# Another order on every engine from a list schedule that holds back fresh TensorE tasks, and scales in two buffers

## The chip, the core and the metric

The kernel runs on one core of one Trainium2 chip. The time is the device time of one execution in microseconds. Before the change the median of three runs is 1036.8 us (1035.57 to 1039.3).

## The reference

One transformer layer with adaptive layer norm, on x of 1024 rows by 512 columns, all in 32-bit floating point, from codes of 4 bits with one scale per 128 input rows.

```python
mod = (silu(c) @ wmod).reshape(1, 6, 1, -1)          # sa, ca, ga, sb, cb, gb: six vectors of 512
ga, gb = sign(ga) * max(|ga|, 0.25), sign(gb) * max(|gb|, 0.25)

h = layernorm(x) * (1 + ca) + sa
q = dequant_matmul(h, qw_q, scales_q)                 # 32 heads of 128; k and v: 8 heads, each for 4 of q
q, k = rope(q), rope(k)                               # dequant: (codes - 8) * scale of the 128-row block
attn = softmax(causal(q @ k.T / sqrt(128)))
x = x + ga * dequant_matmul(attn @ v, qw_o, scales_o)

h = layernorm(x) * (1 + cb) + sb
logits = h @ W_router.T                               # 8 experts, the best two, weights normalized
out = h @ W_base.T + b_base + 2 * sum over experts of combine * (h @ A.T) @ B.T   # rank 16 each
x = x + gb * out
```

## The kernel before

The work runs in eight **laps**, one for each key head with its four query heads (called a group, `g` or `n` in the code). Each engine runs its tasks strictly in the order of a list; semaphores keep the data right. Products of full precision are made of two or three matmuls on high and low parts (`_hi`, `_lo`).

In a lap:
- `project` (L1534): 48 tasks on TensorE (six heads `j`, two halves of the rows `c`, four input blocks `kt`), two matmuls of 512 columns each, into one of three slots of `ring` in PSUM. ScalarE's `first_part` takes the first block with its scale, VectorE's `combine` (L1251) adds the other three, each one into the same accumulator, so a combine also waits for the one before it. `rotate`, `swap`, `rot_sum`, `rot_high`, `rot_low` (VectorE, ScalarE, GpSimd) do the rotary embedding and the split into parts for q and k; `turn_v`, `v_high`, `v_low` those for v.
- `scores` (L1554 to L1556): three matmuls per strip of up to 512 columns, into the same three slots, read by VectorE's `max` (L1307). Then `exp` (ScalarE), `inverse` (VectorE), `norm` (GpSimd).
- `turn` (L1570): four transposes of the probabilities into one of two banks, then `high` (ScalarE, L977), `low` (VectorE, L1314) and `values` (TensorE, L1446 to L1448), three matmuls of 512 columns.
- `ctx_high`, `ctx_low`, then `out` (L1593, L1594), four matmuls of 256 columns, whose result is scaled and added up by VectorE (`add`, L1289) or by ScalarE and GpSimd (L1102, L923).

TensorE runs tasks of neighbouring laps mixed: `project` and `scores` (together called "filling") of one stage beside `turn`, `values` and `out` of another. The transfers are issued on SyncE's queue, in a fixed order that no list touches: per lap the scales (L754, `load_scales`), four pieces of output codes (L762, `out_pieces`) and four of input codes (`qkv_pieces`), where the scales' load waits for the last `combine` of the lap, since there is only one buffer for scales. VectorE's task `scales` (L1243, `query_scales`) then multiplies the query part of the scales by 1/sqrt(128).

The lists are made by a **planner** when the kernel is built. `program_tasks` gives each task an engine, a cost in microseconds and the tasks it comes after; `list_schedule` steps through time, takes the engine that can start first and gives it, of its ready tasks, the most urgent one: that with the longest way to the end, corrected by a table of favours per kind (`FAVOUR`, for the first and last lap `FIRST_FAVOUR` and `LAST_FAVOUR`, for TensorE's per tile `TILE_FAVOUR`). On TensorE a task of the wrong class, filling or other, is put back by `PREFERENCE`; which class is wrong depends on whether filling is less than `LEAD` ahead of its share.

Ahead of the first lap stand the loads, the first layer norm and the modulation vectors (`columns`, L1497: 192 matmuls of one column). Behind the last stand the second layer norm, the router, the low-rank experts and the dense layer.

Of the kernel before, what the change touches and what calls it, by code (L numbers as in the profile page):

```python
# [25 lines left out]
P = 128  # L26
# [68 lines left out]
def group_tasks():  # L95
# [10 lines left out]
    work.add("dve", 0.1, "scales", 0, 0, [("combine", PROJ - 1, 2 * KT - 1, 1)])  # L106
# [5 lines left out]
    for j in range(PROJ):  # L112
        for c in range(2):

            room = ("rot_low", j - 3, c, 0) if j >= 3 else ("turn_v", 1, 0, 1) if j == 2 else ("rot_low", j + 3, c, 1)
            for kt in range(KT):
                u = KT * c + kt
                work.add("pe", 0.475, "project", j, u, [reader(user_before(("project", j, u))), ("codes", kt, 0, 0)])
            work.add("act", 0.5, "first_part", j, KT * c, [("project", j, KT * c, 0), ("scales", 0, 0, 0), room])
            for kt in range(1, KT):  # L120
                u = KT * c + kt
                work.add("dve", 0.62, "combine", j, u, [("project", j, u, 0), ("first_part", j, KT * c, 0)])
    for i in range(ROPES):
        j, c = i // 2, i % 2
        work.add("dve", 0.95, "rotate", j, c, [("combine", j, KT * c + KT - 1, 0), ("swap", j - 1, c, 0) if j else ("turn", ORDER[0], ORDER[0], 1)])
        work.add("act", 1.28, "swap", j, c, [("rotate", j, c, 0)] + [("rot_sum", j - 1, c, 0)] * (j >= 1))
        work.add("pool", 2.7, "rot_sum", j, c, [("swap", j, c, 0)])
        work.add("act", 0.55, "rot_high", j, c, [("rot_sum", j, c, 0)])
        work.add("pool", 1.3, "rot_low", j, c, [("rot_high", j, c, 0)])
# [4 lines left out]
    for t, u in HEADS:  # L134
        p, (h, a, b) = POS[t], strip(t, u)

        room = ("turn", ORDER[p - 4], ORDER[p - 4], 0 if p >= 4 else 1)
        work.add("pe", 3 * 0.463e-3 * max(256, b - a), "scores", t, u,
                 [reader(user_before(("scores", t, u))), ("rot_low", h + 1, 1, 0), room])
        work.add("dve", 0.11 + 1.17e-3 * (b - a), "max", t, u, [("scores", t, u, 0)])  # L140
    for t, h in UNITS:
        m, n = heads(t), heads(t) * (t + 1) * P
        work.add("act", 0.27 * m + 0.87e-3 * n, "exp", t, h, [("max", t, (h + m) * 2 // m - 1, 0)])
        work.add("dve", 0.08, "inverse", t, h, [("exp", t, h, 0)])
        work.add("pool", 0.24 * m + 0.84e-3 * n, "norm", t, h, [("inverse", t, h, 0)])
    for i, (t, kb) in enumerate(KEYS):
        first, last, back = kb == 0, ORDER[POS[t] - 1], 0 if POS[t] else 1
        bank = ("low", *KEYS[i - 2], 0) if i >= 2 else ("v_low", i, 0, 0)
        work.add("pe", 0.44, "turn", t, kb, [bank, ("norm", t, REP - heads(t), 0)])
        work.add("act", 0.5, "high", t, kb, [("turn", t, kb, 0)] + [("values", *KEYS[i - 2], 0)] * (i >= 2))  # L150
        work.add("dve", 0.61, "low", t, kb, [("high", t, kb, 0)])
        work.add("pe", 0.71, "values", t, kb, [("low", t, kb, 0), ("v_low", 1, 0, 0)] + [("ctx_low", last, 0, back)] * first)
        if kb == t:
            p = POS[t] // 2
            room = ("out", p - 2, len(OUTS) - 1, 0) if p >= 2 else ("out", p + 2, len(OUTS) - 1, 1)
            work.add("act", 0.55, "ctx_high", t, 0, [("values", t, t, 0), room])
            work.add("dve", 0.66, "ctx_low", t, 0, [("ctx_high", t, 0, 0)])
    for p in range(PAIRS):
        for u, (h, c) in enumerate(OUTS):
            before = ("add", p, u - 2, 0) if u >= 2 else ("add", p - 1, u + len(OUTS) - 2, 0) if p else ("add", PAIRS - 1, u + len(OUTS) - 2, 1)  # L160
            engine, kind = (("dve", "add"), ("act", "add"))[c]
            work.add("pe", 0.48, "out", p, u, [("ctx_low", ORDER[2 * p + 1], 0, 0), before] + [("codes_o", h, 0, 0)] * (p == 0))
            if c == 0:
                work.add("dve", 0.72, "add", p, u, [("out", p, u, 0)])
# [64 lines left out]
def program_tasks():  # L229
# [102 lines left out]
    for p in range(PAIRS - 1):  # L332
        for i in range(2):
# [4 lines left out]
PREFERENCE, LEAD = 21.1, 1  # L338
FAVOUR = {"ctx_low": 7.8, "high": -7.9, "high_o": 3.8, "low": -16.3, "low_o": 4.2, "max": 7, "output": -5.3,
          "project": -4.6, "rot_high": -11.1, "rot_low": 3.2, "rot_sum": -6.4, "rotate": 8.9, "scale_o": 1.4,  # L340
          "scores": -3.4, "sum": -17.6, "turn": -4.4, "turn_v": -6.6, "v_high": -2.2, "values": 7}
FIRST_FAVOUR = {"add": 15.7, "codes_o": 3.5, "column_out": -9.1, "columns": 4, "combine": 27.1, "ctx_high": 10.1,
                "ctx_low": 0.5, "exp": 0.4, "first_part": 3.5, "high_o": 7.5, "inverse": 1.4, "max": 19.7, "norm":
                -0.2, "normed": 10, "output": 8.8, "rot_high": 9.9, "rot_sum": 1.2, "rotate": 8.2, "scale_o": -8.2,
                "scales": -0.4, "scores": 16, "silu": -9.3, "silu_exp": -4.3, "stats": 2.4, "sum": 15.2, "turn": 5.8,
                "turn_rest": -2.7, "turn_v": -0.8, "turn_x": 10.2, "v_high": 12.7, "v_low": -11.9, "values": 1.9,
                "x_affine": 12.5, "x_full": 3.1, "x_low_a": -3.5}
LAST_FAVOUR = {"affine": -8.4, "aggregate": 3.8, "b_high": 11, "b_low": -2.8, "bias_gate": 2.4, "codes": -3.6,
               "ctx_high": 4.9, "dense": -11.6, "deviation": -2, "experts": -2.7, "first_part": 2.5, "gate_copy":
               -0.8, "gated": 22.9, "h_high": -7, "h_low": 21.8, "high": -17.1, "high_ffn": 4.2, "high_o": -7.1,  # L350
               "inverse": -0.3, "lora": -0.7, "lora_high": 9.5, "lora_low": 2.3, "low": -0.1, "low_ffn": -0.4,
               "low_o": -10.9, "max": 6.7, "mix_copy": -0.1, "mix_gate": -16.3, "mix_turn": -7.1, "norm": -7.1, "out":
               28.2, "output": 3.4, "project": 1.3, "rot_high": -10.3, "rot_sum": 6, "rotate": -3.9, "router": -0.8,
               "scale_o": -2.6, "spread": 8.6, "spread_copy": -3.1, "sum": -1.9, "swap": -1.9, "top": -21.2,
               "top_exp": 3, "top_in": 2.8, "turn": 3.7, "turn_h": -2.7, "v_low": -10.2, "values": -8.1, "variance":
               -3.2}
TILE_FAVOUR = {"out/0": -13, "out/1": -7.1, "out/2": -13.3, "out/3": 24, "project/0": -8.1, "project/1": 16.9,
# [15 lines left out]
def list_schedule(work, after, lead, preference, favour):  # L373
# [30 lines left out]
    ended, orders = {}, {engine: [] for engine in free}  # L404
    for _ in items:
# [9 lines left out]
        def urgency(x):  # L415
            return -way[x] - favour(x) + (preference if engine == "pe" and (x[1] in filling) != behind else 0)
# [3 lines left out]
        if x[1] in filling + others:  # L420
            done[x[1] in filling] += cost
        del ready[engine][x]
        free[engine] = ended[x] = start + cost
        orders[engine].append(x)
        for y in followers[x]:
            waits_for[y] -= 1
            if not waits_for[y]:
                loaded = LOAD * (y[1] in LOADED and not work[y][3])
                ready[work[y][0]][y] = max(work[y][3], loaded + max(ended[z] + signal(work[z][0], work[y][0])
                                                                        for z in after[y]))  # L430
# [52 lines left out]
def build(nc, hid, qkv_w, qkv_s, o_w, o_s, ffn_w, ffn_b, lora_b, c_in, cos_t, sin_t, ident_t,  # L483
          mask_t, spread_t, rank_t, mod_t, out):
    ctx = ExitStack()
    with ctx:
# [23 lines left out]
        scales = sb("scales", [P, PROJ * KT], F32)  # L510
# [88 lines left out]
        scales_loaded, scales_done = sem("scales_loaded"), sem("scales_done")  # L599
# [140 lines left out]
        def _(sp):  # L740
# [12 lines left out]
            def load_scales(n):  # L753
                sp.dma_start(scales[:, :], qkv_s[rows(n, P), :]).then_inc(scales_loaded, 16)  # L754
# [220 lines left out]
        def _(act):  # L975
# [71 lines left out]
            def first_part(n, j, c):  # L1047
# [118 lines left out]
        def _(dve):  # L1166
# [72 lines left out]
            def query_scales(n):  # L1239

                q = scales[:, KT:KT * (REP + 1)]
                dve.wait_ge(scales_loaded, 16 * (n + 1))
                dve.tensor_scalar(q, q, SCALE, None, ALU.mult).then_inc(scales_done, 1)  # L1243

            def combine(n, j, u):
# [5 lines left out]
                dve.scalar_tensor_tensor(a, project_at(j, u), scales[:, KT * j + kt:KT * j + kt + 1], a,  # L1251
# [509 lines left out]
```

## Time and profile before

| | before |
|---|---|
| median of three runs | 1036.8 us |
| the profiled execution, its own time | 1036.63 us |
| its span, first to last instruction | 1034.8 us |
| mean granted TensorE clock, as a share of 2.4 GHz | 0.981 |
| ACT, POOL busy | 743.7 us (72%), 780.1 us (75%) |
| DMA share, bytes | 11.0% of 16 engines, 37.04 MB |

Busy times are the union of an engine's instructions. Matmuls are pipelined and their ends are modelled, so one matmul's record overlaps the next one's. PE is TensorE's matmuls, DVE VectorE, ACT ScalarE, POOL GpSimd. "Idle before" is the time in which the engine had no instruction, put down to the engine whose semaphore came last. The granted clock is a share of the full 2.4 GHz; a stretch at 0.5 runs at 1.2 GHz.

### The profile page before, as it was taken

The page shows a single profiled execution, that of the slowest core. Times are in us where ns is not written, and L with a number is a line of the kernel's source. Part 1 is how long each engine was busy: PE and PEld are TensorE (multiplying, and loading weights), DVE is VectorE, ACT ScalarE, POOL GpSimd, SP SyncE. Part 2 cuts the span into 40 slices and gives each one's busy share as a digit, 9 for nine tenths or more (in the row PEclk, how much of TensorE's full clock was granted, in tenths as well). Part 3 has the DMA queues.
Part 4 walks back from the last instruction along what each step waited for, and adds up shares of the span by engine and source line. Part 5 has one row for each costly group of instructions (what it writes and reads, how often), then busy time and mean ns, then how long its engine had stood idle before and what let it go on. Part 6 is the DMA issues. An engine that isn't in the chain of part 4 may idle for free.

```text
span 1034.8 us, 17805 instructions
## 1 busy us (share of the span) xinstructions
PE 979.9 (95%) x5508; PEld 824.4 (80%) x5508; DVE 888.7 (86%) x2106; ACT 743.7 (72%) x1543; POOL 780.1 (75%) x758
## 2 busy tenths in 40 slices
PE   5999999999999999999999999999999999997787
PEld 5787887798779987898688877997789878986555
DVE  4777899988998899989998999889998999896525
ACT  2555778777878788778777887878877887877320
POOL 4696469856997599958995799669985999568800
PEclk9968999999999999999999999999999999999989
DMA  8211100011001100110001000110012002102002
GB/s 296 98 41 42 61 2 1 22 45 38 1 2 42 62 1 2 32 57 16 1 22 52 32 1 22 36 47 1 1 42 63 1 1 69 45 21 73 1 0 82
DMA packets 20158, 38.18 MB, mean 37 GB/s; under 512 B 3288, under 2 KB 6752, under 8 KB 20064
## 3 DMA queue, kind: packets, MB, share of 16 engines
q1 hardware_dynamic: 20064, 37.04, 11.0%
q8 instruction: 45, 0.74, 0.3%
q14 instruction: 49, 0.40, 0.1%
HBM read 34.94 MB, written 2.10 MB: 36 GB/s over the span
## 4 chain that ended last, share of the span: by engine, by line
PE 60%; DVE 21%; issue 10%; ACT 6%; POOL 1%; DMA 1%; DVEq 0%; SPq 0%; ACTq 0%; POOLq 0%
DVE proj_f L1251 7%; PE bank L1570 7%; PE ring L1534 7%; PE ring L1554 6%; PE ring L1555 6%; PE ring L1556 6%; PE bank L1446 5%; PE bank L1447 5%; PE bank L1448 5%; DVE prob L1264 4%; PE bank L1593 4%; PE bank L1594 3%; PE bank L1497 3%; DVE w_f L1251 3%; DVE acc L1289 2%
## 5 line engine op out<-in xcount | busy, mean ns | idle before, releaser
L930 POOL TENSOR_SCALAR prob<-prob,inv_sum 128x1024 f32<-128x1024 f32 (+7 forms) x256 | 192.3, 761 | 143.4 <-DVE inv_sum L1275 139.0
L1069 ACT ACTIVATE prob<-prob,neg_max 128x1024 f32<-128x1024 f32 (+7 forms) x256 | 197.5, 775 | 56.9 <-DVE neg_max L1307 55.7
L1314 DVE TENSOR_TENSOR pt_lo<-bank,pt_hi 128x512 fp32r<-128x512 f32 x288 | 196.8, 684 | 26.2 <-ACT pt_hi L977 24.8
L977 ACT ACTIVATE pt_hi<-bank 128x512 fp32r<-128x512 f32 x288 | 170.8, 594 | 47.3 <-PE bank L1570 27.5
L1534 PE MATMUL ring<-h_hi,w_hi 128*128 128x512 f32 x384 | 167.1, 435 | 10.6 <-DVE proj_f L1251 8.4
L1570 PE MATMUL bank<-ident,prob 128*128 128x128 f32 x1152 | 173.0, 274 | 2.3 <-DVE pt_lo L1314 1.9
L1570 PEld LDWEIGHTS bank<-ident,prob 128*128 128x128 f32 x1152 | 138.6, 140 | 40.6 <-DVE pt_lo L1314 11.8
L1534 PE MATMUL ring<-h_lo,w_hi 128*128 128x512 f32 x384 | 157.1, 409 | 0.0
L1307 DVE CUSTOM_DVE_ANT_0 prob<-ring,mask 128x512 f32<-128x512 f32 (+5 forms) x256 | 135.4, 532 | 22.3 <-PE ring L1556 22.0
L1251 DVE SCALAR_TENSOR_TENSOR proj_f<-ring,scales,proj_f 128x512 f32<-128x512 f32 x192 | 142.3, 741 | 12.0 <-PE ring L1534 8.4
L1554 PE MATMUL ring<-k_hi,q_hi 128*128 128x512 f32 (+5 forms) x384 | 141.2, 368 | 2.2 <-POOL q_lo L881 1.8
L1593 PE MATMUL bank<-ctx_hi,wo_codes 128*128 128x256 f32 x512 | 134.7, 290 | 3.8 <-DVE acc L1289 1.6
L1446 PE MATMUL bank<-pt_hi,v_hi 128*128 128x512 f32 x288 | 125.7, 437 | 11.3 <-DVE pt_lo L1314 9.7
L1555 PE MATMUL ring<-k_lo,q_hi 128*128 128x512 f32 (+5 forms) x384 | 131.3, 342 | 0.0
L1556 PE MATMUL ring<-k_hi,q_lo 128*128 128x512 f32 (+5 forms) x384 | 131.3, 342 | 0.0
L1594 PE MATMUL bank<-ctx_lo,wo_codes 128*128 128x256 f32 x512 | 130.7, 282 | 0.0
L1289 DVE SCALAR_TENSOR_TENSOR acc<-bank,scale_o,acc 128x256 f32<-128x256 f32 x248 | 108.0, 477 | 9.0 <-PE bank L1594 8.8
L1447 PE MATMUL bank<-pt_lo,v_hi 128*128 128x512 f32 x288 | 114.2, 396 | 0.0
L1448 PE MATMUL bank<-pt_hi,v_lo 128*128 128x512 f32 x288 | 114.0, 396 | 0.0
L1593 PEld LDWEIGHTS bank<-ctx_hi,wo_codes 128*128 128x128 f32 x512 | 96.4, 188 | 15.7 <-issue 6.7
L1534 PEld LDWEIGHTS ring<-h_hi,w_hi 128*128 128x128 f32 x384 | 75.7, 197 | 39.5 <-DVE proj_f L1251 18.2
L1594 PEld LDWEIGHTS bank<-ctx_lo,wo_codes 128*128 128x128 f32 x512 | 96.7, 189 | 4.8
(161 smaller groups left out, 2174.7 us busy)
## 6 DMA issues: line engine op xcount, KB each, us to landing
w_int<-in_qkv_w SPq DMA_DIRECT2D x28, 384.0 KB, 3.0
w_int<-in_o_w SPq DMA_DIRECT2D x32, 256.0 KB, 2.7
acc<-in_mod_t SPq DMA_DIRECT2D x12, 512.0 KB, 3.7
prob<-in_hid SPq DMA_DIRECT2D x4, 512.0 KB, 5.6
out_x<-acc SPq DMA_DIRECT2D x8, 256.0 KB, 2.1
cos_s<-in_hid SPq DMA_DIRECT2D x4, 256.0 KB, 2.8
sin_s<-in_hid SPq DMA_DIRECT2D x4, 256.0 KB, 3.4
w_int<-in_qkv_w SPq DMA_DIRECT2D x6, 128.0 KB, 7.4
```

Source lines behind the costliest of these rows:

```text
L930: ins = pool.tensor_scalar(probs(t, g), probs(t, g), inv_sum[:, u:u + 1], 1.0, ALU.mult, ALU.mult)
L1069: ins = act.activation(probs(t, h + i), probs(t, h + i), ACT.Exp, bias=neg_max[:, u:u + 1], scale=-1.0, accum_out=row_sum[:, u:u + 1])
L1251: dve.scalar_tensor_tensor(a, project_at(j, u), scales[:, KT * j + kt:KT * j + kt + 1], a, ALU.mult, ALU.add).then_inc(combined, 1)
L1314: dve.tensor_tensor(pt_lo[:, u, :], pt_ps[u][:, :], f32(pt_hi[:, u, :]), ALU.subtract).then_inc(pt_lo_done, 1)
L1446: pe.matmul(dst, left[0], right[0], start=start, stop=False)
L1534: mm = pe.matmul(project_at(j, u), w_hi[:, kt, j * HD:(j + 1) * HD], h[:, kt, c * CH:(c + 1) * CH], start=h is h_hi, stop=h is h_lo)
L1554: pe.matmul(dst, qh, k_hi[:, a:b], start=True, stop=False)
L1555: pe.matmul(dst, qh, k_lo[:, a:b], start=False, stop=False)
L1556: pe.matmul(dst, ql, k_hi[:, a:b], start=False, stop=True).then_inc(slot_filled, 1)
L1570: mm = pe.transpose(pt_ps[u][:, h * P:(h + 1) * P], probs(t, h, kb * P, (kb + 1) * P), ident[:, :])
L1593: pe.matmul(dst, codes, ctx_hi[:, p % 2, h, :], start=True, stop=False)
L1594: mm = pe.matmul(dst, codes, ctx_lo[:, p % 2, h, :], start=False, stop=True)
```

## The change

The instructions are the same, but for the buffer of the scales. Four things differ:
- the costs that the planner believes;
- the planner holds back TensorE tasks whose input from another engine has only just arrived (`NEAR`, `SETTLE`), and adds `LATE` to such a task's cost when it takes it anyway;
- other values of `PREFERENCE`, `LEAD` and all four tables of favours;
- `scales` has two buffers with a semaphore each. The load of a lap's scales is issued two laps ahead, behind the loads of codes, and the task `scales` comes after `codes` 1 of the lap before.

```diff
-    work.add("dve", 0.1, "scales", 0, 0, [("combine", PROJ - 1, 2 * KT - 1, 1)])
+    work.add("dve", 0.12, "scales", 0, 0, [("combine", PROJ - 1, 2 * KT - 1, 2), ("codes", 1, 0, 1)])
...
-                work.add("pe", 0.475, "project", j, u, ...)
-            work.add("act", 0.5, "first_part", ...)
-                work.add("dve", 0.62, "combine", ...)
+                work.add("pe", 0.46, "project", j, u, ...)
+            work.add("act", 0.57, "first_part", ...)
+                work.add("dve", 0.66, "combine", ...)
...
-        work.add("pe", 3 * 0.463e-3 * max(256, b - a), "scores", t, u,
-        work.add("dve", 0.11 + 1.17e-3 * (b - a), "max", t, u, [("scores", t, u, 0)])
+        work.add("pe", 3 * 0.46e-3 * max(240, b - a), "scores", t, u,
+        work.add("dve", 0.08 + 1.03e-3 * (b - a) + 0.06 * (a > 0), "max", t, u, [("scores", t, u, 0)])
...
-        work.add("dve", 0.61, "low", ...)      -        work.add("pe", 0.71, "values", ...)
+        work.add("dve", 0.6, "low", ...)       +        work.add("pe", 0.69, "values", ...)
-                work.add("dve", 0.72, "add", ...)
+                work.add("dve", 0.78, "add", ...)
-                work.add("act", 0.6, "add", ...)
+                work.add("act", 0.71, "add", ...)
...
-PREFERENCE, LEAD = 21.1, 1
+NEAR, LATE, SETTLE = 0.45, 0.085, 52.4
+PREFERENCE, LEAD = 30, 20.9
-FAVOUR = {"ctx_low": 7.8, "high": -7.9, "low": -16.3, "max": 7, "project": -4.6, "rotate": 8.9, "scores": -3.4, "sum": -17.6, ...}
+FAVOUR = {"combine": 12.5, "exp": 14.3, "first_part": -13.1, "max": 3.5, "out": 19, "rotate": -6.7, "swap": -31.6, ...}
...
         def urgency(x):
-            return -way[x] - favour(x) + (preference if engine == "pe" and (x[1] in filling) != behind else 0)
+            wrong = preference if engine == "pe" and (x[1] in filling) != behind else 0
+            return -way[x] - favour(x) + wrong + (SETTLE if engine == "pe" and crossed[x] > start - NEAR else 0)
...
+        if engine == "pe" and crossed[x] > free[engine] - NEAR:
+            cost += LATE
...
-                ready[work[y][0]][y] = max(work[y][3], loaded + max(ended[z] + signal(...) for z in after[y]))
+                times = {z: loaded + ended[z] + signal(work[z][0], work[y][0]) for z in after[y]}
+                ready[work[y][0]][y] = max(work[y][3], *times.values())
+                crossed[y] = max((at for z, at in times.items() if work[z][0] != work[y][0]), default=-1.0)
...
-        scales = sb("scales", [P, PROJ * KT], F32)
+        scales = sb("scales", [P, 2, PROJ * KT], F32)
...
+            load_scales(1)
             sp.dma_start(mask_f32, mask_t).then_inc(const_loaded, 16)
...
             for lap in range(NKV - 1):
-                sp.wait_ge(combined, input_part(lap, PROJ - 1, 2 * KT - 1))
-                load_scales(lap + 1)
                 out_pieces(lap)
                 qkv_pieces(lap + 1)
+                if lap + 2 < NKV:
+                    sp.wait_ge(combined, input_part(lap, PROJ - 1, 2 * KT - 1))
+                    load_scales(lap + 2)
```

## Rows read from the trace of the kernel before

**Rows 1.** The page's first part: busy time, share of the span, instructions.
```profile
PE 979.9 (95%) x5508; PEld 824.4 (80%) x5508; DVE 888.7 (86%) x2106; ACT 743.7 (72%) x1543; POOL 780.1 (75%) x758
```
**Rows 2.** Table by stage: window, length, busy us (instructions), PEclk, DMA share, GB/s.
```profile
41.00:61.00 20.00, 19.63 (x123) 16.24 (x123) 17.85 (x24) 12.43 (x20) 19.28 (x16) 1.00 0.32 106
61.00:85.00 24.00, 24.00 (x82) 20.70 (x81) 14.55 (x23) 10.33 (x17) 19.40 (x15) 0.51 0.00 0
...
443.00:554.00 111.00, 108.56 (x632) 91.99 (x631) 103.08 (x246) 88.72 (x186) 91.91 (x86) 1.00 0.08 25
...
950.00:980.00 30.00, 20.23 (x97) 15.07 (x98) 16.01 (x31) 14.74 (x33) 23.50 (x25) 0.89 0.00 1
980.00:1010.00 30.00, 25.67 (x106) 18.59 (x105) 8.45 (x29) 7.38 (x16) 5.02 (x4) 0.89 0.00 1
```
**Rows 3.** Groups by line and form, PE: count | busy us, mean ns | idle before.
```profile
L1534 PE MATMUL ring<-h_hi,w_hi 128*128 128x512 f32 x384 | 167.1, 435 | 10.6 <-DVE proj_f L1251 8.4 <-DVE h_lo L1225 1.5
L1534 PE MATMUL ring<-h_lo,w_hi 128*128 128x512 f32 x384 | 157.1, 409 | 0.0
L1593 PE MATMUL bank<-ctx_hi,wo_codes 128*128 128x256 f32 x512 | 134.7, 290 | 3.8 <-DVE acc L1289 1.6 <-ACT w_f L1102 0.7 <-ACT part_b L1102 0.5
L1594 PE MATMUL bank<-ctx_lo,wo_codes 128*128 128x256 f32 x512 | 130.7, 282 | 0.0
L1446 PE MATMUL bank<-pt_hi,v_hi 128*128 128x512 f32 x288 | 125.7, 437 | 11.3 <-DVE pt_lo L1314 9.7 <-DVE ctx_lo L1319 1.6
L1447 PE MATMUL bank<-pt_lo,v_hi 128*128 128x512 f32 x288 | 114.2, 396 | 0.0
...
L1554 PE MATMUL ring<-k_hi,q_hi 128*128 128x384 f32 x96 | 37.5, 390 | 0.0
...
L1555 PE MATMUL ring<-k_lo,q_hi 128*128 128x384 f32 x96 | 32.3, 336 | 0.0
```
**Rows 4.** What PE waited for: us in total, times, longest.
```profile
PE bank L1446 <- DVE pt_lo L1314: 9.7, 10, 3.3
PE ring L1534 <- DVE proj_f L1251: 8.4, 21, 0.7
```
**Rows 5.** Timeline of PE in a lap: start us, us, instruction.
```profile
402.34 0.48 PE L1446 MATMUL bank<-pt_hi,v_hi 128*128 128x512 f32 x1
402.66 0.40 PE L1447 MATMUL bank<-pt_lo,v_hi 128*128 128x512 f32 x1
...
405.47 0.39 PE L1446 MATMUL bank<-pt_hi,v_hi 128*128 128x512 f32 x1
405.70 0.40 PE L1447 MATMUL bank<-pt_lo,v_hi 128*128 128x512 f32 x1
```
**Rows 6.** Timeline of PE, one place in two laps, with idle before.
```profile
391.53 0.50 PE L1446 MATMUL bank<-pt_hi,v_hi 128*128 128x512 f32 x1 [0.73 <-DVE pt_lo L1314]
...
502.25 0.50 PE L1446 MATMUL bank<-pt_hi,v_hi 128*128 128x512 f32 x1 [0.72 <-DVE pt_lo L1314]
```
**Rows 7.** Timeline of DVE: a combine between others, and three combines in a row.
```profile
254.54 0.74 DVE L1251 SCALAR_TENSOR_TENSOR proj_f<-ring,scales,proj_f 128x512 f32<-128x512 f32 x1
255.20 0.68 DVE L1314 TENSOR_TENSOR pt_lo<-bank,pt_hi 128x512 fp32r<-128x512 f32 x1
...
307.23 2.45 DVE L1251 SCALAR_TENSOR_TENSOR w_f<-ring,scales,w_f 128x512 f32<-128x512 f32 x3
```
**Rows 8.** The tile `scales`: its load, its task, the wait for the load.
```profile
scales<-in_qkv_s SPq DMA_DIRECT2D x8, 12.0 KB, 1.7
...
L1243 DVE TENSOR_SCALAR scales<-scales x8: 175/238/1179, 3.3 to 758.6; 128x16 f32<-128x16 f32 x8
...
  DMA scales<-in_qkv_s: 3.3, 1
```
**Rows 9.** Chain of waits in the start: start us, us, what.
```profile
48.74 2.08 PE ring L1534 x8
...
66.30 3.62 PE ring L1534 x8
```

More of the change, by code:

```diff
@@ L148, in group_tasks @@
         bank = ("low", *KEYS[i - 2], 0) if i >= 2 else ("v_low", i, 0, 0)
[L149 to L152, printed above, removed]
+        work.add("pe", 0.432, "turn", t, kb, [bank, ("norm", t, REP - heads(t), 0)])
+        work.add("act", 0.49, "high", t, kb, [("turn", t, kb, 0)] + [("values", *KEYS[i - 2], 0)] * (i >= 2))
+        work.add("dve", 0.6, "low", t, kb, [("high", t, kb, 0)])
+        work.add("pe", 0.69, "values", t, kb, [("low", t, kb, 0), ("v_low", 1, 0, 0)] + [("ctx_low", last, 0, back)] * first)
         if kb == t:
@@ L335, in program_tasks @@
     return work
-PREFERENCE, LEAD = 21.1, 1
[L339 to L356, printed above, removed]
@@ L357 @@
-TILE_FAVOUR = {"out/0": -13, "out/1": -7.1, "out/2": -13.3, "out/3": 24, "project/0": -8.1, "project/1": 16.9,
[5 rows of a table removed]
+NEAR, LATE, SETTLE = 0.45, 0.085, 52.4
+PREFERENCE, LEAD = 30, 20.9
+FAVOUR = {"add": 1.9, "codes_o": -7.1, "combine": 12.5, "ctx_low": -5.8, "exp": 14.3, "first_part": -13.1, "high_o":
+          3.8, "inverse": -4.2, "low": -4.7, "low_o": 4.2, "max": 3.5, "out": 19, "output": -5.3, "project": 2.8,
+          "rot_high": -5.6, "rot_sum": -3.5, "rotate": -6.7, "scale_o": 1.4, "scores": 0.9, "sum": -0.8, "swap":
+          -31.6, "turn_v": -13.5, "v_high": -12.6, "v_low": -7.7, "values": -3.3}
@@ new lines @@
+FIRST_FAVOUR = {"aggregate": 12.3, "codes_o": 8.1, "ctx_high": -0.6, "ctx_low": 27, "exp": 0.5, "first_part": 5.4,
+                "gate_sign": -6.6, "high": -0.3, "high_o": 7.5, "inverse": 5.2, "norm": -1.7, "normed": 15.9,
+                "output": 8.8, "project": 4.7, "rot_high": -4.8, "rotate": -0.1, "scale_o": -8.2, "scores": -7,
+                "silu": 4, "silu_exp": -5.2, "stats": 3.7, "sum": -7.8, "swap": -7.5, "turn": 6.3, "turn_rest": -1.3,
+                "turn_x": 17, "v_high": -4.6, "v_low": -5.5, "values": -1.2, "x_affine": 4.5, "x_high": -3.5,
+                "x_low_a": 12.2, "x_low_b": -5.9}
@@ new lines @@
+LAST_FAVOUR = {"acc_turn": 1.5, "add": 3.6, "affine": -2.7, "aggregate": -13, "b_high": -2.4, "b_low": 5.6,
+               "bias_gate": -15.5, "codes": -7.7, "codes_o": 14.3, "combine": -0.3, "ctx_low": 23, "deviation": 24.7,
+               "exp": -27.3, "experts": -1.5, "final": -12.4, "first_part": -3.5, "gate_rows": -20, "gated": 1.8,
+               "h_high": 23.8, "h_low": 3.7, "high_ffn": 2, "high_o": -7.1, "inverse": -16, "lora": -21.7, "lora_low":
+               -1.9, "lora_mix": -6.2, "low_o": -10.9, "max": 0.9, "mix_add": 13.8, "mix_gate": -16.3, "out": 37.9,
+               "output": 3.4, "project": -5.4, "rot_high": 1.2, "rot_low": -1.5, "rot_sum": 2.6, "rotate": -1.5,
+               "scale_o": -2.6, "scales": 4.7, "scores": -9.6, "spread": 1.8, "swap": -1.1, "top": 3.6, "top_exp":
+               -5.5, "top_in": 11, "turn": 21.1, "turn_v": -1.7, "v_high": -9.9, "values": 18.2, "variance": -12.8}
@@ L366, in signal @@
+TILE_FAVOUR = {"out/0": -6.5, "out/1": 2.7, "out/2": -21.1, "out/3": -1, "project/0": 7.7, "project/3": 8.6,
[4 rows of a table added]
 def signal(producer, consumer):
```

47 lines of the change are left out of this document (23 added, 24 removed), and 9 rows, old and new, of the table TILE_FAVOUR.

## The prediction

> **What bounds the kernel now.** I read the page's head first, then the table by stage, then the groups by line and form on TensorE, its waits, its timeline, and VectorE's timeline.
>
> The head says PE 95%, DVE 86% [rows 1]. That average hides three parts. Between about 110 and 887 us the same lap repeats: one wait comes back at 391.53 and at 502.25, so a lap is 110.7 us [rows 6], and a stretch of 111 us there shows PE 108.6 us busy, DVE 103.1, ACT 88.7, POOL 91.9 [rows 2]. There are eight laps; about seven lap lengths are of this kind (775 us). The rest is a start of some 110 us, in which 24 us run at a granted clock of 0.51, and a tail of some 110 us after the last scores, where PE is 20.2 us busy of 30, then 25.7 of 30.
>
> In a lap PE seems to have 2.4 us of idle time in 111 (2%) and nothing to gain. The busy figure is misleading. In an undisturbed stream a 512-column matmul lasts 0.39 us in the record but the next one starts 0.23 us later (405.47 to 405.70); the record includes a modelled tail. At 402.34 the first matmul of a "values" task is followed by its second after 0.32 us [rows 5]. Those 0.09 us are counted as busy. They are the cost of a task whose input had only just arrived: the weight load waits with it and isn't hidden behind the matmul before. The groups by line show how much this is, because the first matmul of each task carries it and the second doesn't [rows 3]:
> - values, L1446 against L1447: (437 - 396) ns x 288 = 11.8 us
> - project, L1534 with h_hi against h_lo: (435 - 409) x 384 = 10.0 us
> - scores of 384 columns, L1554 against L1555: (390 - 336) x 96 = 5.2 us
> - output, L1593 against L1594: (290 - 282) x 512 = 4.1 us
>
> That is 31 us, call them bubbles, at 0.09 each some 345 of them. Idle time proper in the laps is 2.4 x 7 = 17 us (111 - 108.6 from [rows 2], seven laps), mostly behind VectorE: pt_lo 9.7 us and proj_f 8.4 us over the span [rows 4], of which 0.73 us recurs at one place in each lap [rows 6]. So PE's laps have 48 us that a better order could reach, and a lap of pure streaming would be 110.7 - 48/7 = 103.9 us.
>
> DVE is the second bound. 103.1 of 111 us is 93%. Part of this is also tail: at 254.54 a combine of 0.74 us is followed by the next instruction after 0.66 [rows 7]. So DVE too could run a lap in less than 103 us; it would not stop PE at 104, but a list that is bad for DVE has little room.
>
> **The change, part by part.**
>
> *Costs of the list.* Every changed cost goes to what the trace shows from start to start: combine 0.62 to 0.66 (254.54 to 255.20), with LATE 0.085 against the 0.09 seen above. The old list believed combine too short and the maxima and the output's add wrong by up to 0.1 us; DVE tasks were thus laid where DVE was still busy, and PE waited (the 0.73 and the like). No instruction gets faster. I value this through the 17 us of idle: one third of it goes, -6 us. Bounds: all of it (-17) and, since a changed list can also place a wait where none was, +8, half of what is there now.
>
> *Holding back (NEAR 0.45, SETTLE 52.4).* A TensorE task whose input from another engine arrived less than 0.45 us before the start is passed over if any other is ready. PE never idles for this in the list, it only swaps. There is always something to swap with as long as scores or project run beside turn, values and out, which they do in a lap. What limits it: only three ring slots feed DVE and two banks lie between turn and values, so each task held back delays the reader that frees the next slot by up to 0.45 us, on a DVE that has 7% left. I take half of the bubbles: 31 / 2 = 15.5 us. Bounds: -31 (all) and +5 (new ones made, about 50 at 0.09).
>
> The weight load is where a page bears on it. The Trainium skill, "TensorE: Matmul & The Clock Gate", section "LDWEIGHTS (loading the stationary operand)", gives a load as columns over 1.2 GHz, 107 ns for 128, and its table lets TensorE pull weight loads ahead of running matmuls. The trace agrees in size (0.09 us more at 402.34 [rows 5]). By that figure the bubbles, all gone, would be an estimated 345 x 0.107 = 37 us rather than 31, and by the pull-ahead a task held back long enough should lose the whole bubble, which is the larger gain among the rivals.
>
> *LEAD 1 to 20.9, PREFERENCE 21.1 to 30, the favours.* LEAD lets project and scores run 20.9 us ahead of their share of PE's work. That gives the hold-back more to choose from. Its cost would come at the end, where the work left over is turn, values and out. The tail's waits (PE idle 9.8 us in 950:980 and 4.3 in 980:1010 [rows 2]) belong to a chain of layer norm, router and lora which has nothing beside it. Tail and start I leave at 0, bounds -8 and +8 for the tail, by the 14 us of idle shown there, of which at most about half looks movable.
>
> *The favour for combine, now 12.5 in all laps.* Combines of one accumulator follow each other with a wait on their own predecessor: three in a row last 2.45 us, 0.85 from start to start ((2.45 - 0.74) / 2), against 0.66 where another instruction follows [rows 7]. Each pair that newly becomes adjacent costs DVE 0.19 us. The list doesn't know this. There are 36 combines per lap. I take 0, because nothing shows which become adjacent; bounds 0 and 15 pairs x 0.19 x 7 = +20 us.
>
> *Scales in two buffers.* One small tensor_scalar per lap (x8) and one 12 KB load (x8) stay. The only time DVE ever waited for that load is once, 3.3 us, and the start of the first instruction is at 3.3 us, so this is the kernel's first load, which stays where it is [rows 8]. Moving the others saves 0. On SP's queue, which is in order, the wait for the last combine of a lap used to stand ahead of the output codes' loads (L762) and now stands behind the loads of the next lap's weights. These loads may go some microseconds earlier; they wait for buffers anyway, and no POOL wait on them stands among the large ones of a lap. In the start one more load of 12 KB stands before the mask. 0 again, bound 0.5 us to either side.
>
> *Sum.* Profiled execution 1036.6 us (span 1034.8 plus 1.8 around it), which is 0.2 below the median of the runs, 1036.8. 1036.6 - 15.5 - 6 = 1015.1, so 1015 us. A lap becomes 107.6 us.
>
> **The rivals.**
> 1. *More: all bubbles go, or the slow clock of the start goes too.* Bubbles give -31 in place of -15.5: 1036.6 - 31 - 6 = 999.6. Or the start: from 61 to 85 us the granted clock is 0.51, 1.2 GHz, with PE 24.00 of 24 us busy [rows 2]; eight matmuls of project last 2.08 us at 48.74 and 3.62 at 66.30 [rows 9], so the 24 us hold work of about 13.8, and up to 10 us would come back: 1015 - 10 = 1005. Against it: columns of modulation weights and projections alternate there by the order of their transfers, which doesn't change, and before 61 PE was busy 19.6 of 20 us as well [rows 2]. The Trainium skill, "TensorE: Matmul & The Clock Gate", section "Part 1: The HAM clock gate", says that activity of the array opens the gate and idleness closes it; here it closed in a stretch in which PE has hardly a gap, so by row and rule together I can't say that another order keeps it open. Together: 1002, chance 0.15.
> 2. *Waits take the place of the bubbles.* A task held back 0.45 us frees its ring slot later, DVE gets its item later, and what PE gains at the weight load returns as idle behind proj_f and pt_lo. For it: DVE at 93%, and these are the two waits that lead now [rows 4]. Against it: the costs now agree with the trace. Bubbles -15.5, idle +8, and 2 lost in the tail: 1031. Chance 0.22.
> 3. *Slower: DVE becomes the bound.* Combines in a row, 0.19 us each over 15 pairs per lap, is 2.9 us per lap, and DVE at 103.1 + 2.9 = 106.0 with its present 7.6 us of waits between is a lap of 113.6 instead of 110.7, +20 us; less half the hold-back's gain, 8: 1048. It decides once more than about 8 new pairs per lap appear (8 x 0.19 x 7 = 10.6 us eats half of the sum). For it: the favour. Against it: the PE order of project alternates with others, and each project task needs a ring slot that only the combine frees. Chance 0.13.
> 4. *It doesn't do what it says*: the real times of arrival differ from the list's by more than 0.45 us, so that the tasks held back aren't those that are late. Then bubbles stay near 31 and the result is luck, within 5 us of now: 1037 to 1041. The bubbles would keep their size but not their place, so this needs the list to be wrong everywhere; chance 0.03.
>
> **How the numbers follow.** Forecast 0.47, rivals 0.15, 0.22, 0.13, 0.03. Changes below 0.3% (3.1 us, 1033.5 to 1039.7) can't be told from none. Of rival 2, 0.14 lies below that band and 0.08 in it; rival 3 has 0.12 above and 0.01 in it; rival 4 falls 0.01 in it and 0.02 above. Faster 0.47 + 0.15 + 0.14 = 0.76, same 0.10, slower 0.14. The forecast's own range is 1005 to 1026. The range that should hold the time 8 times in 10 goes from 1001, by rival 1, to 1038, over rivals 2 and 4; a tenth lies on either side.
>
> **What would show it.** The first against the second matmul: L1446's mean falls from 437 towards 416, L1534's from 435 towards 422, and L1554 of 384 columns from 390 towards 363; L1447 and L1555 stay. PE's waits for pt_lo and proj_f fall from 18 us to about 12. The recurring wait gives a lap of 107 to 108 us. DVE's busy time stays within 1% of 888.7, its share of a lap rises to 95 or 96%. If L1446 falls and the lap doesn't, rival 2 holds; if DVE's busy time in L1251 rises by more than 10 us or three and more combines in a row are common, rival 3. The prediction is wrong if the gaps between first and second matmuls don't shrink, or if the saving lies outside the laps: in the stretch at half clock, or in the tail.

## The result, and the profile after

| | before | after |
|---|---|---|
| median of 20 runs | 1036.96 us | 1029.58 us (1027.44 to 1038.51) |
| ratio, 95% interval | | 0.9949 [0.9931, 0.9968] |
| span of the first profiled execution | 1034.8 us | 1036.7 us |
| span of a second one (e0) | | 1027.2 us |

The change gains about 0.5% (0.8% in e0, a second session, 0.9921 [0.9891, 0.9951]); I had forecast 2.1%. The ratios, and the medians of e3 and e4 below, leave out the executions in a slower state of the chip: three of the 20 of before (1051 to 1054 us), one of e3 and two of e4. The first profile of the changed kernel is one of its long executions, 9 us above the second one. Both stand below, because the 9 us have a place.

Where TensorE begins a lap (its first `project`; laps are counted from 0), in us, read from the traces:

| | lap 1 | lap 7 | end | start part | laps 1 to 6 | last lap and tail |
|---|---|---|---|---|---|---|
| before | 140.1 | 806.6 | 1034.8 | 140.1 | 666.5 | 228.2 |
| after, first profile | 142.4 | 803.3 | 1036.7 | 142.4 | 660.9 | 233.4 |
| after, second (e0) | 133.6 | 794.6 | 1027.2 | 133.6 | 661.0 | 232.6 |

So from before to e0 the change is -5.5 us in six laps, -6.5 in the start, where e0's slow clock is short, and +4.4 in the tail. Of the 5.5 us some 2.6 lie in the four steady laps 2 to 5 (110.7 us before, 110.05 after, by four) and 2.9 in laps 1 and 6, at the edges (112.4 to 110.7 and 111.3 to 110.1).

**The start.** Two executions of the same changed kernel, by stage (length, busy us and instructions of PE, PEld, DVE, ACT, POOL, then the granted clock). The first profile:

```profile
24.00:61.00 37.00, 34.90 (x135) 29.45 (x136) 21.70 (x31) 17.91 (x29) 23.96 (x25) 0.80 0.28 89
61.00:85.00 24.00, 20.65 (x114) 17.53 (x114) 17.13 (x27) 10.66 (x17) 16.22 (x13) 0.88 0.16 56
```

The second:

```profile
24.00:61.00 37.00, 35.09 (x185) 30.41 (x184) 26.88 (x39) 21.11 (x33) 27.12 (x27) 1.00 0.35 117
61.00:85.00 24.00, 20.63 (x98) 15.27 (x98) 21.26 (x31) 13.14 (x21) 23.12 (x19) 0.86 0.04 12
```

From 24 to 61 us PE is busy nearly the same time in both, but with 135 matmuls at a mean granted clock of 0.80 or with 185 at 1.00. The kernel before had its slow stretch (1.2 GHz, 24 us) from 61 to 85 [rows 2]. Worked out from the granted clocks of these windows, the first profile spends some 20 us at 1.2 GHz ((0.20 x 37 + 0.12 x 24) / 0.5) and e0 some 7 (0.14 x 24 / 0.5). If half of such a stretch is taken off as lost, the start part is an estimated 128 us before, 132 in the first profile and 130 in e0. So no profile shows a start that is shorter by its order alone.

Of the changed kernel's 20 times, 14 lie at 1027 to 1031 us and 6 at 1034.5 to 1038.5. Luck of this kind isn't the whole gain: among the executions with a mean granted clock of 0.984 or more, the median is 1034.8 us for the kernel before (17 of those that ran beside the experiments) and 1029.1 for the changed one (13 of 20).

**The laps.** The changed kernel's groups that answer to [rows 3] (first profile; lines are 7 further down):

```profile
L1541 PE MATMUL ring<-h_hi,w_hi 128*128 128x512 f32 x384 | 168.0, 437 | 22.5 <-DVE w_f L1258 10.9 <-DVE proj_f L1258 6.8 <-ACT w_f L1065 2.1
L1541 PE MATMUL ring<-h_lo,w_hi 128*128 128x512 f32 x384 | 155.3, 404 | 0.0
L1600 PE MATMUL bank<-ctx_hi,wo_codes 128*128 128x256 f32 x512 | 131.2, 288 | 3.1 <-DVE acc L1296 1.6 <-DVE ctx_lo L1326 0.9 <-ACT w_f L1109 0.2
L1601 PE MATMUL bank<-ctx_lo,wo_codes 128*128 128x256 f32 x512 | 126.6, 279 | 0.0
L1453 PE MATMUL bank<-pt_hi,v_hi 128*128 128x512 f32 x288 | 122.9, 427 | 1.5 <-DVE pt_lo L1321 1.5
L1454 PE MATMUL bank<-pt_lo,v_hi 128*128 128x512 f32 x288 | 113.8, 395 | 0.0
...
L1561 PE MATMUL ring<-k_hi,q_hi 128*128 128x384 f32 x96 | 35.1, 366 | 0.0
...
L1562 PE MATMUL ring<-k_lo,q_hi 128*128 128x384 f32 x96 | 32.3, 336 | 0.0
```

The differences between first and second matmuls are 33, 9, 32 and 30 ns where they were 26, 8, 41 and 54: 12.7 + 4.6 + 9.2 + 2.9 = 29 us, against 31 before. What I called bubbles is still there; only the scores of 384 columns came near what I had named (366 ns, forecast 363), while values went to 427 (416) and project to 437 (422). The wait of values for pt_lo did go, 9.7 us [rows 4] to 1.5; the wait of project for combine (proj_f and w_f) rose: 8.4 us for proj_f before, in a group with 10.6 us of idle time in all, and 17.7 for both after.

**Why the bubbles were no loss.** [Rows 5] again: values at 402.34 stands right behind four transposes:

```profile
401.93 0.66 PE L1570 MATMUL bank<-ident,prob 128*128 128x128 f32 x4
```

A stretch of the kernel before, TensorE's timeline (start us, us, instruction):

```profile
432.15 0.37 PE L1554 MATMUL ring<-k_hi,q_hi 128*128 128x448 f32 x1
432.35 0.36 PE L1555 MATMUL ring<-k_lo,q_hi 128*128 128x448 f32 x1
432.55 0.37 PE L1556 MATMUL ring<-k_hi,q_lo 128*128 128x448 f32 x1
432.76 1.03 PE L1570 MATMUL bank<-ident,prob 128*128 128x128 f32 x8
433.55 0.45 PE L1554 MATMUL ring<-k_hi,q_hi 128*128 128x448 f32 x1
433.84 0.37 PE L1555 MATMUL ring<-k_lo,q_hi 128*128 128x448 f32 x1
```

Behind the transposes the gap from first to second matmul is 0.29 us where it is 0.20 in the stream. But the first one also starts early. Over laps 1 to 6 of the changed kernel (medians, start to start, tasks that waited for nothing):

```
turn, then turn         0.436      turn, then another task  0.354   (-0.08)
project after another   0.460      project after turn       0.548   (+0.09)
values  after another   0.695      values  after turn       0.782   (+0.09)
```

The next task begins 0.08 us earlier than another `turn` would, and gives 0.09 back: such a switch costs 0.01 us. They are most of the bubbles. Between 110 and 900 us of the kernel before, the gaps from first to second matmul that exceed the usual one by over 0.05 us add up to 29 us more than usual, and 21 of these (238 gaps of 323) stand right behind transposes; in the changed kernel it is 21 of 28 us (233 of 307).

A real wait looks otherwise: the task starts within 0.14 us of the end of the task that releases it. By this limit there were 16 of those per lap before and 13 after; another limit moves the counts by a few.

### The profile page after: what moved, and what is told of

The parts are those of the page before. It is cut to its first block, busy times and chain, and to the rows that moved or that the text cites. A ratio compares the mean times of both kernels' runs of the same rounds, so it can differ in the third digit from the quotient of the medians.

```text
span 1036.7 us, 17805 instructions
## 1 busy us (share of the span) xinstructions
PE 976.1 (94%) x5508; PEld 819.4 (79%) x5508; DVE 890.5 (86%) x2106; ACT 741.1 (71%) x1543; POOL 775.7 (75%) x758
## 4 chain that ended last, share of the span: by engine, by line
PE 57%; DVE 18%; POOL 10%; issue 10%; ACT 4%; DMA 0%; DVEq 0%; SPq 0%; ACTq 0%; POOLq 0%
PE bank L1577 7%; DVE proj_f L1258 6%; PE ring L1541 6%; PE ring L1561 5%; PE ring L1563 5%; PE ring L1562 5%; PE bank L1453 5%; PE bank L1455 5%; PE bank L1454 5%; PE bank L1600 4%; PE bank L1601 4%; POOL proj_f L896 3%; POOL proj_f L894 3%; PE bank L1504 3%; DVE prob L1314 2%
## 5 line engine op out<-in xcount | busy, mean ns | idle before, releaser
L937 POOL TENSOR_SCALAR prob<-prob,inv_sum 128x1024 f32<-128x1024 f32 (+7 forms) x256 | 189.9, 751 | 132.4 <-DVE inv_sum L1282 128.2
L1577 PEld LDWEIGHTS bank<-ident,prob 128*128 128x128 f32 x1152 | 140.2, 141 | 35.1 <-DVE pt_lo L1321 6.1
L1600 PE MATMUL bank<-ctx_hi,wo_codes 128*128 128x256 f32 x512 | 131.2, 288 | 3.1 <-DVE acc L1296 1.6
L1601 PE MATMUL bank<-ctx_lo,wo_codes 128*128 128x256 f32 x512 | 126.6, 279 | 0.0
L1453 PE MATMUL bank<-pt_hi,v_hi 128*128 128x512 f32 x288 | 122.9, 427 | 1.5 <-DVE pt_lo L1321 1.5
```

What stands on the lines that cost most here:

```text
L937: ins = pool.tensor_scalar(probs(t, g), probs(t, g), inv_sum[:, u:u + 1], 1.0, ALU.mult, ALU.mult)
L1453: pe.matmul(dst, left[0], right[0], start=start, stop=False)
L1577: mm = pe.transpose(pt_ps[u][:, h * P:(h + 1) * P], probs(t, h, kb * P, (kb + 1) * P), ident[:, :])
L1600: pe.matmul(dst, codes, ctx_hi[:, p % 2, h, :], start=True, stop=False)
L1601: mm = pe.matmul(dst, codes, ctx_lo[:, p % 2, h, :], start=False, stop=True)
```

## The experiments

The columns: the time, its ratio to the kernel before as it ran in the same session, the lap (mean of laps 2 to 6), TensorE's real waits in a lap with their cost (stall before plus 0.09 behind), and the mean `rotate` of these laps. Laps, waits and rotates are of one profiled execution each. e5, e6, e8 and e9 have two timed executions each, as has e2, and e3 has three.

| run | median us | ratio to before | lap us | real waits | rotate us |
|---|---|---|---|---|---|
| before | 1036.96 | | 110.8 | 16, 5.2 us | 1.06 |
| e0, changed | 1028.91 | 0.9921 [0.9891, 0.9951] | 110.07 | 13, 5.3 us | 1.12 |
| e3, no hold-back | 1053.3 | 1.0173 [1.0087, 1.0259] | 113.32 | 24, 8.1 us | 1.24 |
| e4, scales alone | 1037.4 | 0.9985 [0.9941, 1.003] | 110.68 | 17, 5.5 us | 1.06 |
| e1, e4 with hold-back | 1047.06 | 1.0086 [1.0049, 1.0124] | 111.76 | 21, 6.4 us | 1.18 |
| e2, e4 with new costs | 1056.74 | 1.0178 [1.0103, 1.0254] | 112.75 | 22, 7.5 us | 1.17 |
| e5, changed, rotate of 64 columns | 1015.23 | 0.9779 [0.9746, 0.9811] | 108.71 | 14, 4.7 us | 0.78 |
| e6, before, rotate of 64 columns | 1006.14 | 0.9691 [0.9658, 0.9724] | 106.83 | 8, 1.5 us | 0.64 |
| e8, changed, one SBUF input | 1010.05 | 0.9737 [0.9645, 0.9829] | 107.50 | 14, 3.3 us | 0.69 |
| e9, before, one SBUF input | 1000.33 | 0.9643 [0.9605, 0.9682] | 106.28 | 6, 0.8 us | 0.69 |
| b4, port in the planner | 1031.28 | 0.9943 [0.9904, 0.9982] | 110.08 | 27, 5.1 us | 1.11 |
| b3, same, other favours | 1036.79 | 1.0004 [0.9961, 1.0047] | 110.79 | 18, 5.4 us | 0.97 |
| e10, bias_gate later | 1024.35 | 0.9865 [0.9805, 0.9925] | 110.04 | 13, 5.3 us | 1.12 |

**e0: the changed kernel again.**

> The changed kernel as it is, for a second profile and as the mark for the others. Both theories: 1027 to 1038 us. Theory A (the gain lies in the laps, fewer real waits of PE): the lap is 110.05 us again. Rival B (the gain lies in the start, by where the slow clock falls): the lap is as before, 110.7 us, or the start carries more than half of the difference of 7 us.

The lap is 110.07, as theory A has it, but the real waits that it names as the reason are fewer and no cheaper: 13 with 5.3 us for 16 with 5.2. B holds too: the start carries 6.5 of the 7.6 us by which this span is below that of before, and the 9 us between two profiles of the same kernel say that this part is not the order's alone.

**One part at a time (e3, e4, e1, e2).**

```diff
e3, in the changed kernel
-NEAR, LATE, SETTLE = 0.45, 0.085, 52.4
+NEAR, LATE, SETTLE = 0.45, 0.0, 0.0
e4: the changed kernel with the costs, PREFERENCE, LEAD and favours of before, and
+NEAR, LATE, SETTLE = 0.45, 0.0, 0.0
e1, on e4
-NEAR, LATE, SETTLE = 0.45, 0.0, 0.0
+NEAR, LATE, SETTLE = 0.45, 0.085, 52.4
e2, on e4: group_tasks with the new costs, as "pe", 0.46, "project" for 0.475
```

> SETTLE = 0 and LATE = 0 in the changed kernel, all else kept. If holding back is what saves (my prediction's step), PE's real waits go up and the time rises to that of before or more, 1037 to 1050. If holding back does nothing because the 0.09 us behind the transposes are no loss, the time stays within 5 us of 1030. A caution for both: the favours were chosen with the hold-back in place.

> Two buffers for scales alone, with the costs, the favours and the planner of before. By the prediction 0: 1036 to 1038 us. A rival says that the earlier loads of the output codes free GpSimd and save 2 to 5 us.

> The kernel before with two buffers for scales and the hold-back (NEAR 0.45, LATE 0.085, SETTLE 52.4), old costs and old favours. By the prediction's step the first-against-second difference of L1446 falls by half and 10 to 16 us are saved: 1021 to 1027. If the bubble behind transposes is free and the penalty of 52.4 upsets an order whose favours don't go with it, no saving or a loss: 1035 to 1055.

> Two buffers for scales, the new costs, the old favours, no hold-back. By the prediction's step (costs nearer the trace mean fewer waits) 1031 to 1035. The rival after the last runs: an order is good only with the favours chosen for its costs, so other costs alone spoil it, 1040 to 1060, as did the two runs that took one part alone.

Scales alone is nothing, as forecast. Hold-back alone costs 0.9%, new costs alone 1.8%, and the full change without hold-back 1.7%, beyond the 1037 to 1050 us expected of e3. In e1 the two groups that should have moved (count, busy us, mean ns, idle before) show the first values matmul at 439 ns, not at 416:

```profile
L1454 PE MATMUL bank<-pt_hi,v_hi 128*128 128x512 f32 x288 | 126.5, 439 | 2.9 <-DVE pt_lo L1322 2.4 <-DVE ctx_lo L1327 0.2
L1455 PE MATMUL bank<-pt_lo,v_hi 128*128 128x512 f32 x288 | 114.9, 399 | 0.0
```

None of the parts that were run alone gains anything without the favours chosen for it. That also means that e3 can't say what hold-back is worth in an order chosen without it, nor e1 and e2 what their part gives within the whole. The new favours with the old costs and without hold-back were not run.

**What is left in a lap: the port (e5, e6, e8, e9).** The changed kernel's first profile, VectorE from 489 us (start us, us, instruction):

```profile
489.07 1.03 DVE L1271 TENSOR_TENSOR prob<-proj_f,sin_s 128x512 f32<-128x512 f32 x1
...
492.73 1.60 DVE L1271 TENSOR_TENSOR prob<-proj_f,sin_s 128x512 f32<-128x512 f32 x1
494.26 0.74 DVE L1258 SCALAR_TENSOR_TENSOR w_f<-ring,scales,w_f 128x512 f32<-128x512 f32 x1
```

GpSimd in the same stretch:

```profile
488.28 1.28 POOL L896 TENSOR_TENSOR proj_f<-proj_f,rot_b 128x512 f32<-128x512 f32 x1
489.52 1.75 POOL L888 TENSOR_TENSOR k_lo<-proj_f,k_hi 128x512 fp32r<-128x512 f32 x1
...
492.48 1.31 POOL L894 TENSOR_TENSOR proj_f<-proj_f,cos_s 128x512 f32<-128x512 f32 x1
493.87 1.60 POOL L896 TENSOR_TENSOR proj_f<-proj_f,rot_b 128x512 f32<-128x512 f32 x1
```

And TensorE, with idle before:

```profile
495.05 0.51 PE L1541 MATMUL ring<-h_hi,w_hi 128*128 128x512 f32 x1 [1.19 <-DVE w_f L1258]
```

The rotate at 492.73 ends at 494.33, 0.54 us after GpSimd's instruction ends at 493.79. The one at 489.07 ends at 490.10, 0.54 after 489.56. GpSimd's next instruction in turn takes 1.60 and 1.75 us in place of 1.28. Both operands of rotate are in SBUF; combine, low and max have one in PSUM and keep their times. The late rotate delays the combine that frees TensorE's slot, hence the 1.19 us; it comes back at this place of the lap five times, from 274.9 to 715.1 us.

The two places are like the others. In this trace 77 of 80 rotates start while GpSimd is at work, and of these four in five end 0.54 to 0.56 us behind GpSimd's instruction; in the kernel before it is 69 of 80. GpSimd's instruction that starts during a rotate takes a median of 1.62 us (L896) or 1.74 (L888), where others of the line take 1.29.

The Trainium skill, "SBUF — State Buffer", section "Who interferes with whom", says just this: a VectorE instruction with two SBUF inputs contends with a GpSimd instruction that reads SBUF, and whichever comes second is blocked for the whole of the first. The trace agrees: the rotate ends only behind GpSimd's instruction, 0.54 us with 512 columns, and in e5, with 64 columns, 0.08 us.

The groups of the kernel before show it as one instruction with two lengths, against a subtraction (`low`) of the same shape with an operand in PSUM:

```profile
L1264 DVE TENSOR_TENSOR prob<-proj_f,sin_s 128x512 f32<-128x512 f32 x64 | 66.7, 1042 | 1.2 <-DVE proj_f L1251 0.5
L1314 DVE TENSOR_TENSOR pt_lo<-bank,pt_hi 128x512 fp32r<-128x512 f32 x288 | 196.8, 684 | 26.2 <-ACT pt_hi L977 24.8
```

```diff
e5 (changed) and e6 (before): the rest of the rotated half is left out
-                dve.tensor_tensor(rot_p[i % 2], proj_ring[j % 3][:, cols], sin_s[:, cols], ALU.mult).then_inc(rot_mul, 1)
+                cut = slice(c * CH, c * CH + 64)
+                dve.tensor_tensor(rot_p[i % 2][:, 0:64], proj_ring[j % 3][:, cut], sin_s[:, cut], ALU.mult).then_inc(rot_mul, 1)
e8 (changed) and e9 (before), in place of the same line
+                dve.bn_stats(rot_p[i % 2][:, 0:6], proj_ring[j % 3][:, cols]).then_inc(rot_mul, 1)
```

> The changed kernel, where VectorE's rotate covers 64 of its 512 columns (the rest of the rotated half is left out, so scores and output differ); everything else runs. Theory A (the waits of TensorE that are left in a lap, 3.7 us behind combine, come from rotate standing 0.6 to 1.6 us at the port that it shares with GpSimd): rotate falls to about 0.2 to 1.0 us, VectorE gets some 6 us per lap back, the waits behind combine fall below 1.5 us and the lap from 110.07 to 106 to 108 us; the whole time to 1005 to 1015. Rival (TensorE's switches behind transposes are the loss): the lap stays above 109.5.

> The same cut of rotate in the kernel before. If both orders lose by rotate alike, both fall to laps within 0.5 us of each other. If the old order has its own faults besides (costs that it believed wrong), it keeps a lap about 1 to 2 us longer than that of the changed one without rotate: 107.5 to 109 us.

> The changed kernel, where VectorE's rotate is an instruction that reads one operand of 512 columns in SBUF (bn_stats, 6 columns out) in place of two; the rotated half is left out, so scores and output differ. Cutting the columns to 64 left 0.68 and 0.89 us per rotate, so its length isn't the matter. Theory (a rotate with both inputs in SBUF waits for GpSimd's whole instruction and holds up the next one): now every rotate takes 0.6 to 0.7 us, none over 0.8, and the waits behind combine fall from 3.7 to under 1.5 us per lap; lap 107 to 108, time 1000 to 1012. Rival (it is DVE's load in that stretch, not the port): like the one with 64 columns or slower, lap 108.7 to 110, since this instruction occupies VectorE for eight times the columns.

> The same in the kernel before. Theory: lap 107 to 108.5, at or above that of the changed order, since with the port out of play the new order's fewer waits should show; time 1005 to 1015. If the old order is again the shorter by over 0.5 us per lap, as with 64 columns (106.8 against 108.7), then what the new costs and the hold-back bring isn't there at all and the gain of the change comes from how its rotates happen to meet GpSimd.

Rotate in e5 (64 columns, two inputs):

```profile
L1272 DVE TENSOR_TENSOR prob<-proj_f,sin_s 128x64 f32<-128x64 f32 x64 | 43.5, 680 | 0.9 <-DVE proj_f L1258 0.5
L1272 DVE TENSOR_TENSOR prob<-w_f,sin_s 128x64 f32<-128x64 f32 x16 | 14.3, 892 | 0.1
```

In e8 (512 columns, one input):

```profile
L1271 DVE BATCH_NORM_STATS2 prob<-proj_f 128x6 f32<-128x512 f32 x64 | 43.9, 687 | 0.9 <-DVE proj_f L1258 0.5
L1271 DVE BATCH_NORM_STATS2 prob<-w_f 128x6 f32<-128x512 f32 x16 | 11.0, 685 | 0.1
```

An eighth of the columns saves a third of the time, since most of it is waiting. With all columns but one input the length is the same everywhere, and the lap is shorter still. e8's instruction also writes only 6 columns; that the write isn't what collides is shown by `combine` and `low`, which write 512 columns to SBUF and keep their 0.74 and 0.68 us. So the port costs 110.07 - 107.50 = 2.6 us per lap in the changed order and 110.8 - 106.3 = 4.5 in the old one. e5's lap of 108.7 had fallen between its theory (106 to 108) and its rival (above 109.5), and e8's waits fell to 3.3 us, not under the 1.5 expected.

The surprise, against what I expected of e6 and e9: without the port the **old** order is the better one, by 1.2 us per lap. Its real waits nearly vanish (0.8 us), while the changed order keeps 3.3. With the port it loses 1.9 us more than the changed one and ends 0.7 behind. The changed order doesn't meet GpSimd less often: all 50 rotates of its laps 2 to 6 last over 0.75 us, of the old order's 35. The meetings cost it less, and why isn't shown.

One part of its gain has nothing to do with waits. From e9 to e8 `project`, where nearly all waits fall, grows from 23.0 to 25.0 us per lap (start to start, summed), but all other tasks together fall from 83.3 to 82.5: `out` from 15.8 to 15.3, `values` from 26.4 to 26.1. Why the same matmuls follow each other more closely in that order is open.

**Can it be planned (b4, b3)?**

```diff
+PORT = {"rot_sum": 2, "rot_low": 1, "sum": 1}
...
+        if x[1] == "rotate":
+            running = [b for a, b in pieces if a <= start < b]
+            cost = running[0] - start + 0.54 if running else 0.6
+            held = start + cost
+        if x[1] in PORT:
+            cost += max(held - start, 0.0)
```

with rotate's own cost (1.263 in b4, 1.131 in b3), hold-back, `PREFERENCE`, `LEAD` and all favours searched anew for this planner.

> The changed kernel with a planner that knows the port: a rotate that starts while GpSimd works on rot_sum, rot_low or sum ends 0.54 us after GpSimd's instruction, one that finds GpSimd idle takes 0.6 us, and GpSimd's next instruction waits for it; new favours chosen with that. Same instructions again. Theory (the port is what is left of the laps): rotates fall from 1.12 us to under 1.0 in the mean, waits behind combine from 3.7 to 1 to 2.5 us per lap, lap 107 to 109 us, time 1010 to 1024. Rival (the exact moment at which rotate meets GpSimd can't be planned, since the list's times are off by a microsecond by then): lap 109.5 to 111, time within 6 us of 1029 to either side.

> The same planner with another table of favours, LEAD -5 and SETTLE 46. Theory: lap 107 to 109 us, time 1010 to 1024, like the other. Rival: the two differ by more than 5 us, each by luck.

The gain that the theory forecast didn't come, and both rivals hold in the main: rotates are 1.11 and 0.97 us, laps 110.1 and 110.8, and the two medians lie 5.5 us apart. That the list's times are too rough for it is the likely reason, but these are two plans; they don't show that none can do it.

**The tail (e10).** In e0 GpSimd waited for a load with two sums (L930) queued behind it:

```profile
933.73 1.28 POOL L930 TENSOR_TENSOR acc<-acc,w_f 128x512 f32<-128x512 f32 x1 [1.14 <-ACT w_f L1109]
939.00 1.27 POOL L875 TENSOR_TENSOR prob<-prob,proj_f 128x512 f32<-128x512 f32 x1 [3.99 <-DMA prob<-in_spread_t]
940.23 1.26 POOL L930 TENSOR_TENSOR acc<-acc,part_b 128x512 f32<-128x512 f32 x1
```

and TensorE for those sums:

```profile
944.03 1.94 PE L1611 MATMUL bank<-ident,acc 128*128 128x128 f32 x8 [6.21 <-issue]
```

The wait is for the last of the loads that `bias_gate` (L875) reads, and the planner has no load ahead of it.

```diff
-LOAD, LOADED = 5.0, ("codes_o", "scales", "codes", "high_ffn")
+LOAD, LOADED = 5.0, ("codes_o", "scales", "codes", "high_ffn", "bias_gate", "b_high")
```

> The changed kernel with one fact more in the planner: the tasks bias_gate and b_high come 5 us after their release, since their operands are loaded then. On GpSimd this moves bias_gate behind two sums of the last lap, one h_low, one low_ffn and b_low; no other engine's order changes. Theory: in the changed kernel GpSimd waited 3.99 us for that load with two sums behind it, and TensorE's acc_turn waited 6.2 us for the sums; now this wait falls to 2 to 3.5 us and the time by 2 to 4 us, to 1025 to 1027. Rival (acc_turn would have waited for the output's own chain on ScalarE and VectorE): within 1 us of 1029.

```profile
936.31 1.30 POOL L930 TENSOR_TENSOR acc<-acc,part_b 128x512 f32<-128x512 f32 x1 [1.32 <-ACT part_b L1109]
...
943.02 1.27 POOL L875 TENSOR_TENSOR prob<-prob,proj_f 128x512 f32<-128x512 f32 x1
```

```profile
940.16 1.06 PE L1611 MATMUL bank<-ident,acc 128*128 128x128 f32 x8 [2.38 <-issue]
```

TensorE's wait is 2.38 us in place of 6.21, the time 1024.35 us, 0.9865 of before: the fastest of all versions with the whole computation. Lap 7 starts at 794.6 us in both, so what it gains it gains in the tail: 1027.2 - 1022.5 = 4.7 us. That is a little more than expected, and more than the 3.8 us off the wait. The clock has a part in it: behind e0's long wait the granted clock is 0.54 from 941 to 952 us, with the eight transposes at 1.94 us, and in e10 it is 1.00 there, with 1.06 us for the same eight.

## Why the prediction was wrong

- *Bubbles, -15.5 us: the step that failed.* I took the differences of 8 to 54 ns between first and second matmul for exposed weight loads of late inputs, and half of them, 15.5 us, for gain. Some 21 of the 29 us stand behind transposes, where the next task starts 0.08 us early and pays it back; such a switch costs 0.01 us. They went from 31 to 29 us, and hold-back alone (e1) lost 0.9%. My one example [rows 5] stood behind transposes, and I looked only forward from its start. The real waits were a dozen or so per lap, 5.2 us before and 5.3 after. The sum had a smaller fault too: the groups of [rows 3] count eight laps, and I spread their bubbles over seven. Rival 1's first half (all bubbles gone) fell with it, and rival 2 forecast 1031 for a reason that wasn't so: no bubble was turned into idle time.
- *Costs nearer the trace, -6 us.* The six laps fell by 5.5 us, near the size, but no run shows that the costs did it: with the new costs alone (e2) the time rose by 1.8%, the real waits cost the same as before, and without the port the old order is 1.2 us per lap better. Where the 5.5 us come from is shown only in part.
- *The port: missing.* It held 4.5 of the 6.6 us per lap that lie above TensorE's plain work (an estimated 104.1 us, the sum of the usual start-to-start times of its tasks). DVE's groups had the sign: rotate 1042 ns in the mean for an instruction whose like take 684.
- *Tail, 0 with bounds of 8.* +4.4. One task of GpSimd waits for a load which the planner doesn't know; with it mended (e10) the tail is 4.7 us shorter, the faster clock behind it included.
- *Start, 0, and rival 1's clock.* -6.5 in e0 and +2.3 in the first profile. The slow clock moved and shrank, as that rival said, but it differs from run to run.
- *Rival 3.* Fell: combines of one accumulator in a row became fewer, from some six pairs per lap to none, and DVE's busy time stayed (888.7 us, 890.5).
- *Scales, 0.* Held (e4).

Open: why the changed order keeps 3.3 us of waits without the port, why the port costs it less, and why its `out` and `values` run closer; and the two-input rotate wasn't replaced by a form that computes the same with one SBUF input.

## What to carry to other kernels

Price a gap by both of its sides: measure start to start from before the neighbour to behind it, and call it a loss only if the sum is longer. Before planning an order to a tenth of a microsecond, look for instructions of one shape with widely different durations: there a shared resource may decide, as here, and the list's times are then off by more than the list decides about. A wait on a transfer, put ahead of work on the same queue, is cheap to find and cheap to mend.

## What the runs showed of the hardware that I had not expected

- VectorE with two SBUF inputs against GpSimd: 0.68 to 0.89 us for 64 columns, and up to 1.8 for 512, where one that finds GpSimd idle takes 0.68; behind GpSimd's running instruction it ends 0.54 us later with 512 columns and 0.08 with 64. GpSimd's own next instruction grows from 1.29 to 1.6 or 1.75 us.
- A fp32r matmul behind transposes starts 0.08 us early and its successor 0.09 us late (medians of six laps of the changed kernel).
- The slow clock (1.2 GHz) in the start takes some 20 us in one execution and some 7 in another of one kernel, with PE busy 34.9 and 35.1 of 37 us in the stretch where they part, and the two starts are 9 us apart.
